# Splitting the 32 expert pairs unevenly over the three sets of sums, and reading the first set before the last pairs are added

### What is the reference?

```python
xd = jnp.zeros((E, CAP + 1, D), x.dtype).at[e_flat, slot].set(x[tok])
h = _relu2(jnp.einsum('ecd,eid->eci', xd, w1))
yd = jnp.einsum('eci,edi->ecd', h, w2)
gate = w.reshape(-1)[:, None] * keep[:, None].astype(x.dtype)
y_assign = yd[e_flat, slot] * gate
return jnp.zeros((T, D), x.dtype).at[tok].add(y_assign)
...
x = x + (shared + routed).reshape(orig)      # E, TOPK, CAP, D = 64, 6, 64, 256
```

### What was edited?

The pairs 0 to 24 go to sets 0, 1, 2 in turn, as before. The pairs 25 to 31 go to sets 1, 2, 1, 2, 1, 2, 1. Each pair waits for the one before it in its own set. SyncE waits for set 0 alone and loads its two copies of all blocks (16 DMAs, 256 KB each); then it and ScalarE wait for sets 1 and 2 and load 16 DMAs each. VectorE adds the two parts of set 0 for all blocks when all 16 have landed, and does the other four additions of a block when its four parts are there. The parts have other places in SBUF: set 0 in `joint`, set 1 in `pool_a`, set 2 in `pool_c`.

```diff
+FIRST_SET_ENDS = 25
+SET_OF = [i % SETS if i < FIRST_SET_ENDS else 1 + (i - FIRST_SET_ENDS) % (SETS - 1) for i in range(PAIRS)]
+IN_SET = [SET_OF[:i].count(SET_OF[i]) for i in range(PAIRS)]
...
-        in_pool_c = pool_c.shape[1] // (BLOCK_T * D)
-        part_sum = [[carve(pool_c, n * BLOCK_T * D, BLOCK_T * D) if n < in_pool_c
-                     else joint[:, (n - in_pool_c) * BLOCK_T * D:(n - in_pool_c + 1) * BLOCK_T * D]
-                     for n in range(i * SUMS, (i + 1) * SUMS)] for i in range(BLOCKS)]
+        homes = (joint[:, 0:8192], pool_a, pool_c)
+        part_sum = [[homes[q // 2][:, (2 * i + q % 2) * BLOCK_T * D:(2 * i + q % 2 + 1) * BLOCK_T * D] for q in range(SUMS)]
+                    for i in range(BLOCKS)]
...
         def wait_added(eng, i):
-            eng.wait_ge(added[i % SETS].sem, added[i % SETS].upto(i // SETS + 1))
+            eng.wait_ge(added[SET_OF[i]].sem, 16 * (IN_SET[i] + 1))
+        def wait_set_before(eng, i):
+            if IN_SET[i]:
+                eng.wait_ge(added[SET_OF[i]].sem, 16 * IN_SET[i])
+        def wait_set(eng, s):
+            eng.wait_ge(added[s].sem, 16 * SET_OF.count(s))
...
-                sums_loaded[g].inc(eng.dma_start(part_sum[g][q], acc[r0:r0 + BLOCK_T * P, :].rearrange("(p t) d -> p (t d)", t=BLOCK_T)))
+                (first_loaded if q < 2 else sums_loaded[g]).inc(eng.dma_start(part_sum[g][q], acc[r0:r0 + BLOCK_T * P, :].rearrange("(p t) d -> p (t d)", t=BLOCK_T)))
...
-            for i in range(PAIRS - SETS, PAIRS):
-                wait_added(sp, i)
+            wait_set(sp, 0)
             for g in range(BLOCKS):
-                load_sums(sp, g, range(SETS))
+                load_sums(sp, g, range(2))
+            for s in range(1, SETS):
+                wait_set(sp, s)
+            for g in range(BLOCKS):
+                load_sums(sp, g, range(2, 4))
...
-            for i in range(PAIRS - SETS, PAIRS):
-                wait_added(act, i)
+            for s in range(1, SETS):
+                wait_set(act, s)
             for g in range(BLOCKS):
-                load_sums(act, g, range(SETS, SUMS))
+                load_sums(act, g, range(4, SUMS))
...
+            dve.wait_ge(first_loaded.sem, 16 * 2 * BLOCKS)
             for g in range(BLOCKS):
                 parts_ = part_sum[g]
-                dve.wait_ge(sums_loaded[g].sem, 16 * SUMS)
-                for q in range(0, SUMS, 2):
+                first_sum.inc(v.tensor_tensor(parts_[0], parts_[0], parts_[1], ALU.add))
+            for g in range(BLOCKS):
+                parts_ = part_sum[g]
+                dve.wait_ge(sums_loaded[g].sem, 16 * (SUMS - 2))
+                for q in range(2, SUMS, 2):
                     pair_sum.inc(v.tensor_tensor(parts_[q], parts_[q], parts_[q + 1], ALU.add))
+                dve.wait_ge(first_sum.sem, g + 1)
                 dve.wait_ge(pair_sum.sem, pair_sum.last())
                 pair_sum.inc(v.tensor_tensor(parts_[0], parts_[0], parts_[2], ALU.add))
...
-                if i >= SETS:
-                    wait_added(pool, i - SETS)
+                wait_set_before(pool, i)
                 settle(pool)
-                added[i % SETS].inc(p.indirect_dma_start(acc, bass.IndirectOffsetOnAxis(ap=target[i % WB][:, :], axis=0), ys[i % WB], None,
+                added[SET_OF[i]].inc(p.indirect_dma_start(acc, bass.IndirectOffsetOnAxis(ap=target[i % WB][:, :], axis=0), ys[i % WB], None,
                                                       compute_op=ALU.add))
```

More of the change, by code:

```diff
@@ L368, in build @@
         added = [signal(f"added{i}", 16) for i in range(SETS)]
+        first_loaded = signal("first_loaded", 16)
         sums_loaded = [signal(f"sums_loaded{i}", 16) for i in range(BLOCKS)]
-        pair_sum, final_sum = signal("pair_sum"), signal("final_sum")
+        first_sum, pair_sum, final_sum = signal("first_sum"), signal("pair_sum"), signal("final_sum")
         out_stored = signal("out_stored", 16)
@@ L2070, in targets @@
                     wait_added(dve, i - WB)
-                target_ready.inc(v.tensor_tensor(target[i % WB][:, :], xd[i % WB][:, XW - 1:XW], sum_at[:, i % SETS:i % SETS + 1], ALU.add))
+                target_ready.inc(v.tensor_tensor(target[i % WB][:, :], xd[i % WB][:, XW - 1:XW], sum_at[:, SET_OF[i]:SET_OF[i] + 1], ALU.add))
             take_tokens(0)
```

### What did one profiled run look like?

How to read it: one execution, slowest core, us unless ns; L and a number is a source line. 1 busy time by engine, 2 the same in 40 slices (tenths; PEclk the granted TensorE clock), 3 DMA queues, 4 the chain that set the end, 5 groups by cost and what they waited for, 6 DMA issues and landing times.

```text
span 1376.2 us, 24576 instructions
## 1 busy us (share of the span) xinstructions
PE 1146.5 (83%) x8422; PEld 735.4 (53%) x8422; DVE 906.0 (66%) x1846; ACT 657.7 (48%) x1576; POOL 585.4 (43%) x789
## 2 busy tenths in 40 slices
PE   3799997888899978988899978989899978879940
PEld 2355565665555546655555656655555656654520
DVE  4488876655778866655887865656888755561417
ACT  3655523665454515666544335656544245621630
POOL 1254562220387761210677832200777612234750
PEclk9999998999999999998999999999999999989975
DMA  7365542300243304100343332001333525076879
GB/s 311 119 204 195 182 129 73 93 3 20 86 152 113 110 25 118 47 6 31 120 138 109 103 74 70 25 21 44 124 124 114 187 73 162 9 263 205 158 131 370
DMA packets 120139, 159.58 MB, mean 116 GB/s; under 512 B 11632, under 2 KB 82928, under 8 KB 119280
## 3 DMA queue, kind: packets, MB, share of 16 engines
q1 hardware_dynamic: 105232, 129.64, 30.0%
q0 software_dynamic: 9216, 19.98, 5.6%
q10 hardware_dynamic: 5568, 8.39, 1.7%
HBM read 104.55 MB, written 40.83 MB: 106 GB/s over the span
## 4 chain that ended last, share of the span: by engine, by line
PE 46%; DVE 19%; POOL 12%; issue 9%; ACT 8%; DMA 3%; ACTq 1%; POOLq 0%; SPq 0%; DVEq 0%
PE bank L1160 12%; DVE pool_c L1659 5%; PE bank L1202 4%; PE bank L1083 3%; POOL joint L2138 3%; DVE joint L1675 3%; PE bank L1381 3%; PE bank L1340 3%; PE bank L1366 3%; POOL xn L2145 2%; PE bank L1465 2%; PE bank L1305 2%; ACT joint L830 2%; DVE pool_c L1700 2%; PE bank L1181 2%
## 5 line engine op out<-in xcount | busy, mean ns | idle before, releaser
L1160 PE MATMUL bank<-xm,joint 128*128 128x512 f32 x544 | 272.0, 625 | 21.4 <-DVE pool_c L1659 15.6
L2138 POOL TENSOR_TENSOR joint<-joint 128x512 f32<-128x512 f32 x128 | 168.4, 1317 | 246.8 <-DVE joint L1675 246.2
L1659 DVE SCALAR_TENSOR_TENSOR pool_c<-bank,params,pool_c 128x511 f32<-128x511 f32 (+2 forms) x216 | 161.2, 747 | 86.6 <-ACT pool_c L791 81.2
L1160 PEld LDWEIGHTS bank<-xm,joint 128*128 128x128 f32 x544 | 99.8, 197 | 125.8 <-issue 93.3
L1851 DVE TENSOR_REDUCE nmax<-bank 128x1 f32<-128x384 f32 (+3 forms) x176 | 109.6, 638 | 57.3 <-PE bank L1341 56.5
L830 ACT ACTIVATE joint<-bank,dt_ 128x64 f32<-128x64 f32 x512 | 111.7, 342 | 31.1 <-PE bank L1083 31.1
L1202 PE MATMUL bank<-wout,pool_c 128*128 128x256 f32 x512 | 121.8, 381 | 1.2 <-DVE pool_c L1700 1.2
L1202 PEld LDWEIGHTS bank<-wout,pool_c 128*128 128x128 f32 x512 | 95.9, 190 | 33.7 <-issue 22.2
L2132 POOL DMA_INDIRECT xslot<-xrow,slots x96 | 97.0, 1010 | 34.9 <-issue 20.4
L800 ACT ACTIVATE pool_c<-pool_c 128x512 f32<-128x512 f32 x64 | 40.3, 629 | 135.8 <-DVE pool_c L1659 135.8
L1700 DVE TENSOR_TENSOR pool_c<-xn,pool_c 128x512 f32<-128x512 f32 x64 | 90.0, 1406 | 21.5 <-POOL xn L2145 21.5
(11 more groups left out here) (272 smaller groups left out, 2399.6 us busy)
## 6 DMA issues: line engine op xcount, KB each, us to landing
pool_b<-dA_rows SPq DMA_DIRECT2D x64, 256.0 KB
pool_b<-dec_rows SPq DMA_DIRECT2D x96, 128.0 KB, 3.5
joint<-pool_b SPq DMA_DIRECT2D x96, 128.0 KB, 2.4
acc<-xrow SPq DMA_DIRECT2D x13, 640.0 KB, 6.1
joint<-dA_rows SPq DMA_DIRECT2D x32, 256.0 KB, 3.1
dA_late<-dA_rows SPq DMA_DIRECT2D x32, 256.0 KB, 3.9
xslot<-xrow SPq DMA_DIRECT2D x16, 321.0 KB, 4.7
pool_b<-xslot SPq DMA_DIRECT2D x64, 80.2 KB, 2.5
```

The source lines that it names most:

```text
L1160: last = mm(bank[:, :], win[:, k, col:col + P], xm[:, k, :], start=(k == 0), stop=(k == KD - 1))
L1659: ins = v.scalar_tensor_tensor(out=cv[:, n:L], in0=bank[:, 0:L - n], scalar=convw[:, ci, TAPS - 1 - n:TAPS - n], in1=cv[:, n:L], op0=ALU.m ...
L2138: M_ready.inc(p.tensor_tensor(M[u % 2][:, hs_, :], Lx[:, hs_, :], cbm[:, c * P:(c + 1) * P].unsqueeze(1).to_broadcast([P, 4, P]), ALU.mult))
```

### How long did it take before?

| | us |
|---|---|
| median of 3 runs | 1379.34 |
| lowest, highest | 1378.56, 1380.21 |
| the profiled execution | 1377.98 |
| its span in the trace | 1376.2 |

### What happened to the run time?

The kernel needs nearly the same time, 0.14% less.

| | us |
|---|---|
| after, median of 21 runs | 1375.72 (1374.03 to 1378.18) |
| before, 21 runs beside them | 1377.28 (1374.35 to 1380.21) |
| ratio after/before | 0.9986, 95% interval 0.9979 to 0.9992 |
| the profiled execution after, its span | 1376.96, 1375.1 |

The change makes the kernel faster by 0.14%, which is 1.9 us (1.1 to 2.9). Forecast were 5.6 us. The ratio is not the quotient of the two medians, which are 1.6 us apart; differences of times in us are taken from ratios throughout, and those of stretches from traces. In a second comparison, in another session on the chip, the same kernel had a ratio of 0.9973 (0.9962 to 0.9984), or 3.7 us. The gain is small in both.

A forecast was written before the change was run, and what follows sets the result against it. The DMA engines, at about 400 GB/s, were taken to bound the tail once the loads start. 10.5 + 0.6 - 4.5 - 1.0 made it 5.6 us faster: 1373.8 us, range 1370.3 to 1378.5.

The forecast's parts named there:

- What is removed from the tail: Tail after the last add: 16 of 48 loads, 10.5 us at 400 GB/s, and one addition of the last block, 0.6 us.
- leftovers: Tail: 1.0 us off the gain for what little of the first set is left to load and the first waits.
- What two chains cost by themselves: Last adds without loads: pairs 25, 27, 29, 31 at about 4.1 us each end at about 1336.7, 2 us later.
- How late the adds land beside the loads: Last adds: 5 us each beside the early loads, the last landing near 1339, 4.5 us later than before.
- The way in which the forecast said that the kernel could get slower: Longer chain: each of 4 adds takes 8 us, last lands near 1349, time about 1383 us; chance of slower 0.11.
- When the early loads start: Start of the tail: pair 24's landing seems to release pair 27 at 1323.5, so loads start near 1323.
- The account of the DMA engines: Beside the adds: 1.07 us of all engines per add, five open adds plus 10.5 us of loads, about 16 us.
- What bounds the tail: Tail blocks: VectorE about 2.8 us a block, DMA 2.6 us for loads plus the stores, so DMA still bounds.

### Why the direction was right and the gain fell short of the forecast

**The main cause of the outcome.** The change saves 10.9 us behind the last indirect add and gives 7.9 us of it back by landing that add later. Adds and early loads use the same DMA engines, and the adds are a chain of waits. Count from the issue of pair 24, the last of the 32 indirect adds that both kernels issue alike: in the kernel before the last add landed after 17.5 us, with only the two chains (the last seven adds in two sets in place of three, no early loads) after 19.4 us, with only the early loads (three sets kept, loads from another tensor) after 22.4 us, and with both after 25.4 us. So the early loads cost 4.9 us and the two chains 1.9 us. The 1.1 us that are left over are no more than two traces of the same kernel differ (25.4 and 26.3 us). What remains as a gain is 3.0 us in the traces (58.9 against 55.9 us), 1.9 us (0.14%) in the timed runs and 3.7 us in a second comparison. The forecast had given a change within 0.2%, which is what the first comparison has, a chance of 0.12.

**How near the forecast time was: in part luck.** The forecast was 1373.8 us, measured were 1375.72. The forecast started from 1379.34 us for the kernel before, the median of 3 runs; over the 21 runs of the comparison that kernel had 1377.28. These 2.1 us brought the measured time nearer to the forecast and have nothing to do with the change.

**What is removed from the tail: right.** The forecast was 10.5 us for 16 loads at 400 GB/s, 0.6 us for one addition, less 1.0 us for leftovers: 10.1 us. Measured: 41.4 against 30.5 us from the last landing to the end, 10.9 us (12.0 in the second trace of the kernel after). The early loads were all there at 1339.1, 5.5 us before the last landing, so nothing was left over.

**What two chains cost by themselves: right.** The forecast was 2 us. With the chains alone the last landing came 1.9 us later, and the time rose by 0.19% (0.09 to 0.29%). From the issue of the longer chain's first add (pair 25) to its last landing it is 17.6 us, as forecast. It is made up otherwise: each of the four links took 3.68 to 3.80 us to land, where the forecast took 4.1, and between a landing and the issue of the next add there is a turnaround of 0.86 us (4.65 us from issue to issue for a landing of 3.79).

**How late the adds land beside the loads: the step that failed.** The forecast let an add take 5 us beside the loads, about 0.9 us more than alone, and put the last landing 4.5 us later than in the kernel before, at 1339. Measured: 7.9 us later. The forecast's 1339 is four links of 5 us, 20 us in all, with nothing between them. Measured from the same point, the issue of pair 25, are 23.5 us: four landings, 21.0 us together, and three turnarounds, 2.6 us. The turnarounds are thus the larger part of the miss; the forecast had room for them in its 2 us for the chains alone and left them out where it took 5 us an add. The landings came near the forecast sum, and not in the way it was meant. They took 3.81, 7.51, 5.63 and 4.00 us, against 3.79, 3.80, 3.73 and 3.68 us with no loads beside them. The loads added 5.95 us where 3.6 were forecast, nearly all of it in the two links that lay inside the 15.7 us of loads; that the forecast took an add alone for longer than it is made up for part of this. With half of the early loads only the adds open in that shorter stretch were late (one took over 8 us to release the next) and the last landing came 23.5 us after pair 24. The way in which the forecast said that the kernel could get slower (8 us for each of the four adds) is nearly what happened to one add of four; the loads last for 15.7 us, and that is two links.

**When the early loads start: sooner than forecast.** The forecast read the issue of pair 27 at 1323.5 in the kernel before as released by the landing of pair 24, and so had the loads start near 1323, 5.7 us after pair 24's issue. In the kernel after they were issued 4.24 us after it (1323.42 against 1319.18), and 3.7 to 4.1 us after it in the other traces of kernels with early loads. Pair 24 lands that early, then, and its landing is hardly what pair 27 waited for; what it was is not known.

**The account of the DMA engines: right, but an upper bound.** The forecast took 1.07 us of all engines for an add, and some 6 us free beside the adds. The trace of before has the engines 60% busy, at 67 GB/s, between 1323.4 and 1334.8 us, and the kernel that kept three chains beside the early loads kept them full (busy share 1.01 and 1.02) and was 6.2 us faster than before. That is what filling the free time is worth. The kernel after doesn't reach it: its engines are full for 15.7 us, and then, with the loads done, at a busy share of 0.41 for 5.5 us, because only one or two adds are open and each waits for the one two before it. That idle time is 3.2 us (0.59 of 5.5 us), most of the 3.9 us by which the traces of the two kernels differ (55.9 against 52.0 us from pair 24's issue to the end); that the one is the reason for the other is argued here and was not tested by itself.

**What bounds the tail: wrong, at little cost.** The forecast was that the DMA engines still would, with VectorE at 2.8 us a block. VectorE's additions run back to back from 1350.6 to 1372.6 us, 2.75 us a block, and wait for no load after the first; with three additions for a block in place of four it waited before every block, and the stretch from the first of these additions to the end fell by 0.9 us. The two were so close that the length of the tail (31 us forecast, 30.5 measured) did not suffer. The Trainium skill, page "VectorE: DVE Perf Modes", section "The TRN2 errata — SBUF-src ops pay a fixed extra latency per instruction", gives an fp32 `tensor_tensor` of 512 elements 691 ns; the additions here take 684 to 692 ns, so it agrees.

**Why an add is late beside a load.** Not because of where the loads read: loads from another tensor did the same (7.63 and 6.40 us). A long backlog of loads is not needed either: with at most four loads open, one add still took 8.3 us to release the next one. What is shown is that adds are late while 16 or 8 loads that were issued at once are running, save beside their last few us, and on time when they have ended. With the early loads issued four at a time, each four after the landing of the four before, the later adds were less late (the last one landed in 4.5 us with four loads beside it); whether fewer open loads did that or the pauses between them was not told apart. The Trainium skill, page "DMA: Bandwidth & Descriptors", section "Queues, rings and completion order", has each DMA engine go round the queues that hold work and take a packet of several descriptors from each. By that rule a queue's depth would not matter, only that it holds something; the add of 8.3 us beside four loads agrees, the shorter ones behind it leave it open. Nor do the add's own packets take longer. These are the queues between 1324 and 1334 us, with packets, MB and share of the 16 engines, of the kernel before and of the one after (q0 has the adds, q1 the loads):

```profile
q0 software_dynamic: 716, 0.65, 60.5%
```

```profile
q1 hardware_dynamic: 1544, 2.83, 81.4%
q0 software_dynamic: 350, 0.31, 19.7%
```

By the profile's count a packet of an add thus comes to 0.135 us alone (60.5% of 160 us of engine time for 716) and to 0.090 us beside the loads. The delay lies between the packets or behind the last of them, not in them. How much of it is waiting for the engines' turn and how much is a longer way to HBM under load was not measured apart.

### What carries over to other kernels?

Work moved beside a chain of dependent DMAs is not free where the DMA engines look half idle. Take the busy share, not the GB/s (here 67 GB/s was a share of 0.60), as a first estimate of what is free; it errs on the safe side here, since the packets of the adds took less of the engines' time beside the loads than alone. Take the longer landing for every link that lies inside the overlap, plus the turnaround of every link. The costs of fewer chains and of a busier engine add up: keep as many chains open as before when bulk loads run beside them, since the same overlap was worth 6.2 us with three chains and 1.9 to 3.7 us with two. Throttling the bulk loads did not protect the adds enough to pay; it made the loads end later.

### What did the runs show of the hardware that was not expected?

- An indirect add of 128 rows of 1 KB landed in 3.7 to 4.1 us alone. Beside 16 early loads of 256 KB issued at once, the adds of the chain that were issued after the loads and at least 4.7 us before the last of them had landed took 5.3 to 7.9 us; beside 8 loads, one issued 3.2 us before the last had landed took 4.04 us. With at most 4 loads open one add took 8.3 us to release the next, and a later one landed in 4.5 us.
- Indirect adds at 67 GB/s hold the DMA engines at a busy share of 0.60; plain 256 KB loads and stores move 376 GB/s at 0.99 over the whole tail, and about 405 in its middle. Beside loads a packet of an add is counted with 0.090 us of an engine's time, alone with 0.135 us.
- The issue of an indirect add, 1.56 us on GpSimd in nearly every case, took 1.88 us in the kernel after where it fell among VectorE's additions of the first set (1340.58, with the additions at 1339.13 to 1344.03), 1.90 us in its second trace, and 1.72 us in the kernel with half of the early loads at such a place (1332.48). This was seen, not tested.
